# Order of work inside a slot of an attention stage: value matmuls ahead of transposes, exp and row scaling ahead of the high part

**Profiler page.** How to read it: one execution, slowest core, us unless ns; L and a number is a source line. 1 busy time by engine, 2 the same in 40 slices (tenths; PEclk the granted TensorE clock), 3 DMA queues, 4 the chain that set the end, 5 groups by cost and what they waited for, 6 DMA issues and landing times.

```text
span 3191.4 us, 75342 instructions
## 1 busy us (share of the span) xinstructions
PE 2715.4 (85%) x20560; PEld 2659.2 (83%) x20561; DVE 2050.6 (64%) x6460; ACT 1753.3 (55%) x4642; POOL 1703.5 (53%) x1842
## 2 busy tenths in 40 slices
PE   0122999999999999999999999993199999999998
PEld 0112999999999999999999999993199999999998
DVE  6773888888888888878888878874322222222222
ACT  0123877777777777777777777772333333333333
POOL 1476466665656656656666666542044444444444
PEclk9999999999999999999999999996599999999999
DMA  3321000000000000000000000003422222222222
GB/s 104 73 66 30 12 14 13 18 14 14 17 14 14 19 12 19 14 11 19 14 14 17 14 14 17 11 17 104 127 36 38 35 37 35 37 35 37 36 36 31
DMA packets 130269, 98.73 MB, mean 31 GB/s; under 512 B 54189, under 2 KB 119370, under 8 KB 130106
## 3 DMA queue, kind: packets, MB, share of 16 engines
q0 software_dynamic: 42032, 41.71, 7.9%
q1 hardware_dynamic: 88202, 56.62, 6.7%
HBM read 58.94 MB, written 39.05 MB: 31 GB/s over the span
## 4 chain that ended last, share of the span: by engine, by line
PE 68%; DVE 12%; issue 7%; POOL 5%; DMA 3%; SPq 3%; ACT 1%; DVEq 1%; POOLq 0%; ACTq 0%
PE bank L1113 15%; PE bank L1003 15%; PE bank L980 12%; PE bank L1128 8%; PE bank L989 5%; PE bank L1121 3%; SPq L399 3%; POOL xs L542 2%; PE bank L950 2%; DVE p_lo L1296 2%; PE bank L1013 2%; DVE oT L1309 2%; DVE qh L1255 2%; PE bank L959 1%; POOL who L635 1%
## 5 line engine op out<-in xcount | busy, mean ns | idle before, releaser
L1003 PE MATMUL bank<-p_hi,vs 88*128 88x262 f32 x3456 | 676.8, 305 | 34.5 <-DVE oT L1309 26.1
L980 PE MATMUL bank<-kT,qh 128*128 (+1 forms) x4000 | 650.5, 293 | 60.6 <-ACT prob L798 54.8
L980 PEld LDWEIGHTS bank<-kT,qh 128*128 128x128 f32 x4000 | 545.7, 189 | 68.1 <-issue 67.2
L805 ACT ACTIVATE p_hi<-bank 88x384 fp32r<-88x384 f32 (+1 forms) x800 | 381.5, 477 | 338.2 <-PE bank L989 333.7
L1003 PEld LDWEIGHTS bank<-p_hi,vs 88*128 88x128 f32 x3456 | 494.5, 191 | 54.3 <-issue 41.8
L1285 DVE TENSOR_REDUCE nmax<-bank 128x1 f32<-128x262 f32 (+1 forms) x800 | 339.6, 425 | 209.3 <-PE bank L980 182.8
L1507 DVE TENSOR_TENSOR stage<-stage,bank 128x384 f32<-128x384 f32 x276 | 153.0, 554 | 477.3 <-ACT stage L891 362.4
L798 ACT ACTIVATE prob<-bank,nmax 128x262 f32<-128x262 f32 (+1 forms) x800 | 378.9, 474 | 132.1 <-DVE nmax L1285 126.0
L891 ACT ACTIVATE stage<-bank 128x384 f32<-128x384 f32 x276 | 135.4, 491 | 562.4 <-PE bank L1113 555.9
L1296 DVE TENSOR_TENSOR p_lo<-bank,p_hi 88x384 fp32r<-88x384 f32 (+1 forms) x800 | 430.9, 539 | 3.7 <-ACT p_hi L805 3.6
L1003 PE MATMUL bank<-p_lo,vs 88*128 88x262 f32 x2304 | 407.4, 285 | 0.0
(11 more groups left out here) (190 smaller groups left out, 4962.2 us busy)
## 6 DMA issues: line engine op xcount, KB each, us to landing
xe<-x SPq DMA_DIRECT2D x32, 281.2 KB
wd<-WdT SPq DMA_DIRECT2D x1, 4608.0 KB, 16.9
x_in<-xs SPq DMA_DIRECT2D x32, 133.4 KB
x_res<-xs SPq DMA_DIRECT2D x32, 132.0 KB
out<-hres SPq DMA_DIRECT2D x32, 132.0 KB
n_rows<-n SPq DMA_DIRECT2D x32, 132.0 KB
who<-who_out,slot_u POOLq DMA_INDIRECT x192, 3.3
stage<-WgT SPq DMA_DIRECT2D x8, 384.0 KB, 3.6
```

The costliest lines, as they stand in the source:

```text
L805: nc.scalar.activation(p_hi[:, :, 128 * r:128 * r + n], bank[2 + r % 2][0:TILE, 0:384].rearrange("p (t q) -> p t q", t=3)[:, :, 0:n], ACT. ...
L980: ins = pe.matmul(bank[r % 2][0:n, 0:KEEP], qh[:, q, 128 * r:128 * r + n], kT[:, bass.ds((b & 1) * 4 * KEEP + k * KEEP, KEEP)], start=(i = ...
L1003: ins = pe.matmul(bank[4 + j][:, 0:KEEP], vs[:, t, part], p[:, t, at], start=(n == 0 and t == 0), stop=(n == len(products) - 1 and t == 2))
```

**Timings so far.**

| What | Number |
|---|---|
| Median time of 3 runs | 3195.49 us (3194.9 to 3196.26) |
| The profiled execution: its time, its span | 3193.17 us, 3191.4 us |
| Busy over the span: PE, PEld, DVE, ACT, POOL | 85%, 83%, 64%, 55%, 53% |
| Matmuls of L950 (20 to a batch) from 400 to 2000 us | 540, which is 27 batches, 59.3 us each |
| DVE, mean of one: row maximum L1285, accumulation L1309, low part L1296 | 425, 469, 539 ns |
| DVE, mean of one from 400 to 2000 us: reciprocal L1290 | 151 ns |
| ACT, mean of one: exp L798, row scaling L778, high part L805 | 474, 506, 477 ns |
| ACT L805: idle before it, and what ended most of it | 338.2 us, PE bank L989 333.7 us |
| ACT L798: idle before it, and what ended most of it | 132.1 us, DVE nmax L1285 126.0 us |

**Computes.**

```python
def _L0_attn_ref(x, w_qkv, b_qkv, w_l, b_l, w_w, b_w, w_proj, b_proj):
    qkv = (x @ w_qkv + b_qkv).reshape(Bq, Nq, 3, H, D).transpose(2, 0, 3, 1, 4)
    q, k, v = (qkv[0] * SCALE, qkv[1], qkv[2])
    attn = jnp.einsum('bhnd,bhmd->bhnm', q, k)
    attn = jnp.einsum('bhnm,hg->bgnm', attn, w_l) + b_l[None, :, None, None]
    attn = jax.nn.softmax(attn, axis=-1)
    attn = jnp.einsum('bhnm,hg->bgnm', attn, w_w) + b_w[None, :, None, None]
    out = jnp.einsum('bhnm,bhmd->bnhd', attn, v).reshape(Bq, Nq, Cq)
    return out @ w_proj + b_proj
...
h = _L0_tok_ref(x, ...)                      # keeps 262 of 375 rows
h = h + _L0_attn_ref(_layernorm(h), ...)     # 32 batches, 12 heads
h = h + _L0_ffn_ref(_layernorm(h), ...)
```

**Patch.** In TensorE's slot the value matmuls (`av`) come ahead of the transposes (`turn`). In ScalarE's slot the high part (`p_hi_out`) comes behind exp and row scaling. No instruction is added or taken away, the lags in slots are the same, and VectorE's and GpSimd's programs are untouched.

```diff
@@ ScalarE, body
                     if prev and r == ROUTE + 4:
                         soft2(b - 1)
-                    for bb, q in lagging(b, r, LAG_T, prev, this):
-                        p_hi_out(bb, q)
                     if this:
                         exp_out(b, r)
                     for bb, q in lagging(b, r, 1, prev, this):
                         row_scale(bb, q)
+                    for bb, q in lagging(b, r, LAG_T, prev, this):
+                        p_hi_out(bb, q)
                     if this and r == LAG_AV:
                         v_hi_a(b)
@@ TensorE, body
                     if this:
                         scores(b, r)
+                    for bb, h, j in lagging_heads(b, r, LAG_AV, prev, this):
+                        av(bb, h, j)
                     for bb, q in lagging(b, r, LAG_T, prev, this):
                         turn(bb, q)
-                    for bb, h, j in lagging_heads(b, r, LAG_AV, prev, this):
-                        av(bb, h, j)
                     if nxt and r == HNT:
```

**After the run.** Change in run time: +17.9%.

The changed kernel took 3767.51 us (3765.46 to 3769.9) against 3195.19 us for the kernel before: 572 us more, a ratio of 1.1793 with a 95% interval of 1.1773 to 1.1813. The profiled execution has a span of 3766.9 us.

A forecast was written before the change was run, and what follows sets the result against it. The closed ring was to bound attention instead of TensorE: 59.5 us plus 13 us of other VectorE work make about 72.5 us a batch, 13.2 more, 422 us in 32 batches. Forecast 3615 us, 3500 to 3720 8 times in 10.

The forecast's parts named there:

- The ring: VectorE and ScalarE, attention: row maximum, exp, row scaling, high part, low part, next row maximum, passed once per slot, 2.38 us.
- the plain round: Attention slot without VectorE's other work: five legs, together 2.38 us, 59.5 us for 25 slots.
- The rest of VectorE's work: VectorE, attention: other work between low part and next row maximum lengthens the loop, estimated at 13 us a batch.
- the four operations of each slot: VectorE, attention: they take 25 x 1.584 = 39.6 us a batch by durations, less where they overlap.
- The batch before: Attention, kernel before: a batch takes 59.3 us, from which the forecast rise of 13.2 us was counted.
- TensorE would have slack and wait for exp, ahead of the scores: TensorE, attention: once the loop bounds, TensorE has slack and waits for exp ahead of the scores; no separate size.
- the value matmuls' new place is hardly felt: TensorE's slot, attention: placing the value matmuls ahead of the transposes hardly matters; no separate size given.
- The other way: Attention: with slack in the loop, TensorE's waits for exp and accumulation end, 80 us, giving 3116 us; faster 0.04.

**Why the prediction was right in direction and short in size.**

**The ring.** The prediction said that ScalarE's new order closes a loop passed once per slot: row maximum, exp, row scaling, high part, low part, next row maximum. This is the main cause of the 572 us. It rests on two facts of this kernel: the low part of a tile stands in VectorE's program ahead of the next row maximum, and the high part it needs now stands behind exp and row scaling, which need this slot's row maximum. Shown by four runs: ScalarE's new order alone took 3745.7 us against 3186.9 before; the whole change with the low part one slot later took 3273.9 us; with VectorE's other work ahead of the low part, 3286.5 us; and with row scaling taken out of the loop by putting the high part ahead of it, 3535.4 us, with the plain round falling from 2.30 to 1.90 us. The Trainium skill (PSUM — Partial Sum Buffer, Engine vs sequencer instructions) says that VectorE's and ScalarE's queues are strictly first in, first out. The trace agrees: scores that TensorE had finished at 1314.40 us got their row maximum only at 1316.68, because the low part ahead of it in VectorE's queue was held until 1316.20.

**The length of the plain round.** Forecast 2.38 us, measured 2.30 us; 25 times the legs of such a slot, in which VectorE has no other work, give 57.25 us instead of 59.5. The difference comes from row scaling, which was put in with its whole duration of 0.51 us although the next ScalarE instruction starts 0.40 us after it; each of the other legs came within 0.02 us.

**The rest of VectorE's work: the step that failed.** The prediction put the work between the low part and the next row maximum at 13 us a batch. The trace gives 17.65 us, and this term carried the miss: 4.65 us a batch are 149 us in 32 batches, and the forecast rise of 422 us lies 150 us under the measured 572. VectorE's busy time was near right (49.2 us a batch taken; 48.8 measured before, 49.2 after). Two things were wrong in what was made of it.

The first is the share taken off for the four operations of each slot. The 13 us leave 36.2 us for them; after the change they hold VectorE for 33.7 us, 2.5 less. By their durations they come to 1.584 us a slot, but counted to the next start, or to their own end where VectorE then idles, they hold it for 0.35 (row maximum), 0.08 (reciprocal), 0.47 (accumulation, behind which VectorE idles) and 0.47 us (low part). The overlap had been seen and taken as 0.14 us a slot; it is about 0.24. The Trainium skill (Perfetto Trace Analysis, DVE / Act Engine Instruction) says that a profiled duration runs until the writes are acknowledged, while the next instruction may begin its prefetch when the one before it has finished executing. The trace agrees: a row maximum lasts 0.42 us and the next instruction starts 0.34 us after it.

The second is idle time inside this work, which the prediction put at nothing. It is 2.14 us a batch, in which VectorE mostly waits for results of its own small instructions while the ring stands still. 49.2 less 33.7 is 15.5, and 15.5 + 2.14 gives the 17.65.

**Three smaller errors.** Other waits inside the ring, set to nothing, add 1.64 us a batch, and the shorter plain round takes 2.25 off: 57.25 + 17.65 + 1.64 gives the measured 76.54 us, where 59.5 + 13 gave 72.5. The batch before was taken as 59.3 us, from a count of whole batches in 1600 us, and measures 58.6, which adds 0.7 to the rise. In 32 batches these are 52, -72 and 22 us. They nearly cancel, so it is chance that the 149 us of the failed term meet the miss of 150 us so closely.

**TensorE would have slack and wait for exp, ahead of the scores.** It had slack (busy 82% instead of 95% in the middle of the stage), but the wait is elsewhere. From 400 to 2000 us it waited 180.4 us for accumulation to free the value matmuls' bank, against 24.2 us before, and for exp only 33.8 us. Accumulation stands behind the row maximum in VectorE's program, so it moves with the ring.

**That the value matmuls' new place is hardly felt.** In the company of ScalarE's half this holds: the whole change costs 572 us over its kernel before, ScalarE's new order alone 559. By itself it does not. With TensorE's new order alone the kernel took 3321.5 us against 3186.9. The waits show the transposes coming later there, and the high and low parts with them: from 400 to 2000 us the high part waited 478.3 us for the transposes (284.5 before), and the low part 227.2 us for the high part (1.1 before).

**The other way.** The prediction's strongest case against itself was that earlier exp and value matmuls end TensorE's waits for exp and accumulation, worth 80 us. Neither half did that alone: from 400 to 2000 us these waits were 67.3 us before, 202.8 us with ScalarE's new order and 98.0 us with TensorE's, and both kernels are slower. With the low part one slot later, which opens the ring, they did shrink, to 26.2 us. But TensorE then waited 77.6 us for the later low part, and the kernel took 3273.9 us against 3187.9. Whether the gain can be had without those new waits was not run.

**What to carry to other kernels.**

When engines pass tiles to each other and each runs its program in order, look for a ring: follow what an instruction waits for, and what stands ahead of that in its own engine's program, until you are back at the first. A ring that closes within one slot is a floor for the slot, whatever the busy shares say, and everything between two of its members counts, idle time included. Add its legs from start to start, not by durations, and open it by a lag of one slot more, or move what does not belong to the ring into its waits.

**What the runs showed of the hardware.**

TensorE's granted clock was 0.94 from 1000 to 1600 us in the kernel after, against 0.99 before: short stretches at 1.2 GHz, half of full speed, 218 us of the 1600 us from 400 on, against 24 us before. The waits of TensorE ahead of them were mostly for accumulation. The mean score matmul went from 293 to 318 ns. The ring was hardly longer for it. In the kernel after, the plain slot 15 of a batch took 2.30 us both at 1.2 GHz (6 slots that lay there by more than half) and at 2.4 GHz (14 slots), and slot 24, one with other VectorE work, 3.57 us at both (8 and 12). Only slot 0 was longer in the batches where it fell at 1.2 GHz, 2.90 us (8) against 2.40 (13).
